# Early-fusion transformer and LSTM experts on 8 cores: batch 0 alone goes ahead of the attention loop, two batches' later stages move into it

## The chip, the cores and the metric

The kernel runs on the 8 cores of one Trainium2 chip. Every core runs the same program on its own 90 query tokens and computes keys and values of all tokens for itself; the cores exchange nothing. The metric is the device time in microseconds of the slowest core, lower is better. A core has TensorE (PE), VectorE (DVE), ScalarE (ACT), GpSimd (POOL) and SyncE (SP); DMAs are issued from SP and from ACT, and each of the two has a queue of its own. The trace gives two clock levels that the throttle grants to TensorE, shown as 1.00 (2.4 GHz) and 0.50 (1.2 GHz).

## The reference, cut to what matters

```
tokens = einsum(patches, W) + b                     # 4 images, 196 patches of 588 values -> 128
h0  = concat([cls + pos, tokens + pos, text])       # 4 batches x (1 + 196 + 512) = 709 tokens of 128
n1  = layernorm(h0)
q, k, v = split(n1 @ w_qkv)                         # 8 heads of 16
att = softmax(q k^T * scale + bias[clip(i - j)]) v
x   = layernorm(n1 + att @ w_out)                   # then an MLP with gelu, residual, layernorm
h1  = h0 + layernorm(x + mlp(x))
logits = layernorm(h1) @ router_w ; top 2 of 8 experts
out = h1 + sum of 2 weighted LSTM experts           # a scan over the 4 batches as time steps
```

(The residual layout is shortened; what the change touches is everything from the patches to the first softmax.)

## The kernel before, in words

`front_phase` does the embedding, the normalisation, the projections and the attention; `expert_phase` does the LSTM experts. Order is written out by hand: each engine has one fixed instruction stream, and semaphores make it wait for the others.

**Ahead of the loop**, for each batch b: `embed(b)` on PE multiplies the image patches by the weights (30 matmul instructions, L900). `text_stats(b)` and `sum_tokens(b)` on DVE take the statistics of the text rows, add the position table to the embedded rows out of PSUM and finish mean and variance (L781, L769 to L772, L108, L112). `own_text(b)` on POOL (L680) adds the position of the core's own rows. `norm_terms(b)` on POOL makes the reciprocal deviation (L122) and a shift (L715). `apply(b)` on ACT (L564, four tiles) and on DVE (L789, three tiles) write the normalised tokens `n1`. PE transposes them (`turn_dense`, L922), ACT copies them to `xT` (`copy_tokens`, L590), PE projects keys, queries (`project_dense`, L926, L930) and values (L936), ACT writes the high part of keys and queries (`keep_dense`, L581, L573), DVE the low part (`low_dense`, L797, L805), SP stacks both by DMA into `kS` (`stack_keys`, L529), POOL spreads the queries over heads (`spread_queries`, L701) and keeps the core's own rows (`keep_own`).

PE's stream before is: `embed` 0, 1, 2, 3, `turn_dense(0)`, `project_dense(0)`, `turn_dense(1)`, `project_dense(1)`, `scores(0)`, loop.

**The loop** runs over n. Four batches times six score tiles of 120 rows make N = 24 tiles. In iteration n, PE does `scores(n+1)` (L1005), one piece, and `turn(n-2)` (L1017, transposes of the probabilities). From n = 5 on, every third iteration also has `values` (L1033), and the one after it `sums` (L1044), which waits for `copy_out` on ACT (L646). DVE does `bias_logits(n)` (L834), the copy of a turned half (L862) and what is due of a piece; ACT does the copy of the other half (L640), the exponential (L656) and the copy of the piece. A **piece** is a sixth of the work of batch 2 or 3: transposes in two parts, keys in two parts, values in two parts. Before there are 12 pieces, at n = 0 to 11. The order on ACT within an iteration is: copy of the turned half, exponential, piece, `copy_out`.

```
scores(0)
for n in range(N + TURN_LAG + 2):
    if n + 1 < N:
        scores(n + 1)
    if n < PIECES_N:
        project_piece(n)
    ...
    if TURN_LAG <= n < N + TURN_LAG:
        turn(n - TURN_LAG)
```

After the loop come a closing MLP per pair of batches and the experts, which the change does not touch.

Of the kernel before, what the change touches and what calls it, by code (L numbers as in the profile page):

```python
# [22 lines left out]
P = 128  # L23
CORES = 8
B = 4
# [61 lines left out]
def every_partition(ap, n):  # L87
    return bass.AP(tensor=ap.tensor, offset=0, ap=[[0, P], [1, n]])
# [107 lines left out]
def mlp_outer(pe, keep, c, S, bank, gr):  # L196
# [5 lines left out]
    ins.then_inc(S["m2_psum"], 1)  # L202

# [174 lines left out]
def front_phase(nc, d, keep, c, C, ps, loads):  # L378
# [5 lines left out]
    with ExitStack() as ctx:  # L384
# [12 lines left out]
            weights_in patches_early vectors_early ident_in cols_in rows_in heads_in qkv_in  # L397
# [3 lines left out]
            kq_psum q_hi_ready k_hi_ready k_lo_ready piece_psum piece_copied lo_pieces  # L401
# [25 lines left out]

        DENSE = 2
        TURN_A, TURN_B, KEYS_A, KEYS_B, VALUES_A, VALUES_B = PIECES = range(6)
        PIECES_N = (B - DENSE) * len(PIECES)  # L430
        CUT = BANK // P

        turn_banks, kq_banks, v_banks = (ps[:, n * BANK:(n + 2) * BANK] for n in (2, 4, 6))
# [4 lines left out]
        def piece(f):  # L438
            return DENSE + f // len(PIECES), f % len(PIECES)

        def piece_bank_no(f):
            return 6 if f in (1, 3) else 7
# [5 lines left out]
        def at_piece(b, kind):  # L448
            return (b - DENSE) * len(PIECES) + kind
# [12 lines left out]

        def tokens_psum(b, t):

            first = (0, 2 * BANK, 3 * BANK)[t] if b == 0 else (b % 2) * BANK + t * HID
            return ps[:, first:first + HID]
# [34 lines left out]

        @block.sync
        def _(sp):
# [28 lines left out]
            stack_keys(0)  # L532
            stack_keys(1)
# [18 lines left out]
        def _(act):  # L552
            act.dma_start(patches[:, 0, EARLY, :], d["patches"][0][:, EARLY, :]).then_inc(S["patches_early"], 16)
            act.dma_start(patches[0:LAST_ROWS, 0, PCH - 1, :], d["patches"][0][0:LAST_ROWS, PCH - 1, :]).then_inc(patches_in[0], 16)
            for b in range(1, B):
                load_patches(act, b)
# [30 lines left out]
            def copy_tokens(b):  # L587

                act.wait_ge(S["n1_turned"], b + 1)
                act.activation(xT[:, b % 2, :], turn_banks[:, 0:PLACES * P], ACT.Copy).then_inc(S["xT_ready"], 1)  # L590

            def keep_dense(b):

                act.wait_ge(S["kq_psum"], b + 1)
                keep_keys(b, kq_banks[:, 0:TE], 0, TE).then_inc(S["k_hi_ready"], 1)
                keep_queries(b, kq_banks, TPAD).then_inc(S["q_hi_ready"], 1)
# [33 lines left out]
            copy_values(0)  # L630
            keep_dense(1)
            copy_values(1)
            apply(3)
            act.wait_ge(S["tokens_psum"], B)
# [13 lines left out]
            for n in range(N + TURN_LAG + 2):  # L648
# [9 lines left out]
                if n < PIECES_N:  # L658
                    read_piece(n)
# [8 lines left out]
        def _(pool):  # L668
# [23 lines left out]
            def spread_queries(b):  # L692
# [67 lines left out]
        def _(dve):  # L760
            dve.memset(s["logits"][:, :, T:TPAD], 0.0)
# [38 lines left out]
            def low_queries(b, bank, first):  # L800
# [3 lines left out]
                for g in range(GROUPS):  # L804
                    dve.scalar_tensor_tensor(s["qT_lo"][:, b % 2, g, :], bank[:, first + g * P:first + g * P + NQ],  # L805
# [64 lines left out]
            for n in range(N + TURN_LAG + 3):  # L870
# [7 lines left out]
                if n < PIECES_N:  # L878
                    low_piece(n)
# [705 lines left out]
```

## Time and profile before

| | |
|---|---|
| median of 3 runs | 196.7 us (196.56 to 196.97) |
| the profiled execution, its own time | 196.43 us |
| its span, slowest core (core 0) | 194.3 us |
| spans of the 8 cores | 190.1 to 194.3 us |
| PE busy | 168.0 us (86%) |
| DVE, ACT, POOL busy | 123.7, 115.3, 76.0 us |
| mean granted TensorE clock, core 0 | 0.956 (core 2: 0.991) |

The span is the time between the first and the last instruction in the trace. The profiled execution took 2.1 us more than its span. Matmuls are pipelined: a row's duration covers the group from first start to last end, and the ends are modelled.

### The profile page before, as it was taken

To read this page: it belongs to the slowest core of one execution; us is meant where nothing else is said; L and a number is where in the kernel's file an instruction comes from. 1 tells how busy PE (TensorE), PEld (TensorE's weight loads), DVE (VectorE), ACT (ScalarE), POOL (GpSimd) and SP (SyncE) were. 2 spreads that over 40 slices of the span, in tenths; PEclk is the share of its full clock that TensorE was granted. 3 is DMA by queue.
4 is the path that set the end of the run, shared out by engine and by line. 5 is a ranking of instruction groups with operands and counts; after the bars stand their busy time and mean duration, and the time that the engine had idled before them with its cause. 6 is when DMAs were issued, how large, how long until landed. Compare 5 with 4: busy or idle time off the path is not lost. (4 is left out here: it accounts for less than half of the span.)

```text
span 194.3 us, 4432 instructions; the slowest of 8 cores (190.1 to 194.3 us)
## 1 busy us (share of the span) xinstructions
PE 168.0 (86%) x1503; PEld 150.1 (77%) x1503; DVE 123.7 (64%) x443; ACT 115.3 (59%) x314; POOL 76.0 (39%) x164
## 2 busy tenths in 40 slices
PE   0798973979799899989885999879799999999993
PEld 0698962867687788868774998768698888999991
DVE  4006877274856778796676705777849799956443
ACT  0200376496584777478922698657458788756561
POOL 0012857780510092241222424746436365334231
PEclk9999999699999999999998559999879999999999
DMA  6999996574720579800000000000000000000000
GB/s 182 246 302 285 226 280 155 125 170 124 206 62 3 135 241 393 250 3 3 0 3 0 2 3 2 0 0 3 0 0 0 5 7 6 3 0 10 0 3 21
DMA packets 7272, 16.81 MB, mean 87 GB/s; under 512 B 1746, under 2 KB 3426, under 8 KB 6994
## 3 DMA queue, kind: packets, MB, share of 16 engines
q1 hardware_dynamic: 6290, 14.11, 25.8%
q10 hardware_dynamic: 960, 2.43, 4.4%
q8 instruction: 12, 0.20, 0.4%
q14 instruction: 10, 0.08, 0.1%
HBM read 13.44 MB, written 0.18 MB: 70 GB/s over the span
## 5 line engine op out<-in xcount | busy, mean ns | idle before, releaser
L1207 ACT ACTIVATE e_gate<-ps,k_b 128x181 f32<-128x181 f32 (+3 forms) x120 | 39.0, 377 | 18.1 <-PE ps L1406 16.8
L1406 PE MATMUL ps<-k_n2T,k_Wi 128*128 128x90 f32 (+1 forms) x240 | 45.1, 287 | 0.0
L1406 PEld LDWEIGHTS ps<-k_n2T,k_Wi 128*128 128x128 f32 x240 | 41.7, 212 | 0.2
L1405 PE MATMUL ps<-e_start,k_Wh 128*128 128x181 f32 (+1 forms) x128 | 34.4, 351 | 2.6 <-DVE e_start L1311 2.6
L1266 POOL TENSOR_TENSOR e_ig<-e_gate 128x181 f32<-128x181 f32 (+2 forms) x24 | 11.3, 471 | 34.4 <-ACT e_gate L1207 34.4
L1405 PEld LDWEIGHTS ps<-e_start,k_Wh 128*128 128x128 f32 x128 | 20.1, 198 | 5.1 <-DVE e_start L1311 3.5
L900 PE MATMUL ps<-f_w_tok,f_shared 128*128 128x128 f32 (+5 forms) x120 | 17.5, 316 | 6.6 <-DMA f_w_tok<-in_tok_W 6.0
L656 ACT ACTIVATE f_logits<-f_logits,f_top 120x709 f32<-120x709 f32 x18 | 16.0, 887 | 10.8 <-DVE f_top L834 10.7
L900 PEld LDWEIGHTS ps<-f_w_tok,f_shared 128*128 128x128 f32 (+5 forms) x120 | 16.7, 196 | 7.2 <-DMA f_w_tok<-in_tok_W 6.4
L834 DVE CUSTOM_DVE_ANT_0 f_logits<-ps,f_bias 120x709 f32<-120x709 f32 x18 | 15.9, 894 | 3.6 <-issue 3.6
L1005 PE MATMUL ps<-f_kS,f_q_hi 128*120 128x512 f32 (+1 forms) x48 | 17.5, 365 | 0.6 <-DVE f_top L834 0.4
L1017 PE MATMUL ps<-k_ident,f_logits 120*128 120x120 f32 x108 | 14.8, 268 | 2.8 <-DVE f_shared L862 1.8
L564 ACT ACTIVATE k_Wi<-k_Wh,f_shift,f_rstd 128x128 f32<-128x128 f32 x16 | 6.6, 485 | 16.4 <-POOL f_shift L715 16.4
L862 DVE COPY f_shared<-ps 128x360 f32<-128x360 f32 x24 | 12.7, 530 | 4.5 <-PE ps L1017 4.1
L1017 PEld LDWEIGHTS ps<-k_ident,f_logits 120*128 120x128 f32 x108 | 11.6, 141 | 5.0 <-DVE f_shared L862 2.5
L1005 PE MATMUL ps<-f_kS,f_q_lo 128*120 128x512 f32 (+1 forms) x48 | 14.2, 332 | 0.0
L488 POOL TENSOR_TENSOR f_oT<-f_oT,f_inv 128x90 f32<-128x90 f32 x7 | 2.6, 364 | 27.6 <-DVE f_inv L868 27.6
L1423 PE MATMUL ps<-k_Wo,e_hs 128*90 128x128 f32 x64 | 12.1, 280 | 1.1 <-POOL e_hs L1275 1.0
L1405 PE MATMUL ps<-e_state,k_Wh 128*128 128x90 f32 x64 | 12.1, 271 | 0.0
L640 ACT ACTIVATE f_shared<-ps 128x360 f32<-128x360 f32 x24 | 11.2, 466 | 1.1 <-PE ps L1017 1.0
L781 DVE BATCH_NORM_STATS2 f_stats<-k_Wh 128x6 f32<-128x128 f32 x16 | 3.5, 279 | 12.8 <-DMA k_Wh<-in_text 12.7
L1327 DVE TENSOR_TENSOR e_state<-e_gate,e_tc 128x181 f32<-128x181 f32 (+1 forms) x16 | 7.5, 468 | 6.3 <-ACT e_tc L1214 5.9
(155 smaller groups left out, 360.5 us busy)
## 6 DMA issues: line engine op xcount, KB each, us to landing
k_Wi<-in_Wi SPq DMA_DIRECT2D x1, 2048.0 KB, 8.2
k_Wh<-in_Wh SPq DMA_DIRECT2D x1, 2048.0 KB, 14.2
f_bias<-in_bias SPq DMA_DIRECT2D x6, 332.3 KB, 17.5
f_shared<-in_patches ACTq DMA_DIRECT2D x3, 574.0 KB, 9.8
k_Wh<-in_text SPq DMA_DIRECT2D x4, 384.0 KB, 14.6
f_kS<-f_k_hi SPq DMA_DIRECT2D x8, 177.5 KB, 2.9
f_kS<-f_k_lo SPq DMA_DIRECT2D x8, 177.5 KB, 3.2
k_w_mlp<-in_w_mlp SPq DMA_DIRECT2D x2, 256.0 KB, 3.6
```

Of the source, the lines that this page charges most:

```text
L640: act.activation(probs_at(n, 0), turned_at(0), ACT.Copy).then_inc(S["turned_act"], 1)
L656: act.activation(logits_at(n)[:, 0:T], logits_at(n)[:, 0:T], ACT.Exp, bias=s["top"][:, n:n + 1], scale=-1.0).then_inc(S["exp_done"], 1)
L834: dve.tensor_tensor_reduce(logits_at(n)[:, 0:T], scores_at(n)[:, 0:T], s["bias"][:, n % RT, :], -1.0, HIGHEST, ALU.add, ALU.min, s["top"][ ...
L862: dve.tensor_copy(probs_at(n, 1), turned_at(1)).then_inc(S["turned_dve"], 1)
L900: return pe.matmul(tokens_psum(b, t)[0:m, :], patches[0:rows, b, k, first:first + m], w_tok[0:rows, k, :], start=k == 0, stop=k == PCH - 1)
L1005: ins = pe.matmul(scores_at(n)[:, x:y], q, s["kS"][:, g, b % RING, x:y], start=part == "q_hi", stop=part == "q_lo")
L1017: ins = pe.transpose(turned_at(half)[:, t, :], logits_at(n)[:, k0:k0 + P], keep["ident"][0:ROWS, 0:ROWS])
L1207: act.activation(gate(u, g), gate_psum(u, g), ACT.Tanh if g == GG else ACT.Sigmoid, bias=keep["b"][:, UNITS[u][1], g:g + 1]).then_inc(S["g ...
L1266: pool.tensor_tensor(s["ig"][:, rank(u) % 2, 0:WIDTH[st]], gate(u, IG), gate(u, GG), ALU.mult).then_inc(S["ig_ready"], 1)
L1405: pe.matmul(out, keep["Wh"][:, e, cols], begin(u, H), start=True, stop=False)
L1406: ins = pe.matmul(out[:, 0:x.shape[1]], keep["Wi"][:, e, cols], x, start=st == 0, stop=True)
L1423: ins = pe.matmul(y, s["hs"][:, e, st, :], keep["Wo"][:, e, :], start=False, stop=e == E - 1)
```

## The change

What it does:

1. PE's order. `embed(0)`, `embed(1)`, `turn_dense(0)`, keys and queries of batch 0, `embed(2)`, values of batch 0, `turn_dense(1)`, `scores(0)`, keys and queries of batch 1, then the loop, with `embed(3)` in iteration 0.
2. Pieces. The values of batch 1 become two pieces ahead of the twelve; the fourteen pieces stand at n = 1 to 14. PSUM banks are given out anew for this.
3. DVE, ACT and POOL are ordered to match: `apply(2)` and `low_dense(1)` at n = 1, `text_stats(3)` and `sum_tokens(3)` at n = 2, `apply(3)` at n = 6 (on ACT too, between the piece and `copy_out`), `keep_dense(1)` on ACT at n = 0. `norm_terms(0)` on POOL goes ahead of `own_text(1)`. The low part of the queries gets a semaphore of its own, and DVE writes the low keys first.
4. Loads. Text 0 and 2 go to ACT's queue (text 0 ahead of image 1), SP's queue is shortened, the `rows` table is loaded for 90 partitions rather than 128, two of six bias tiles stay ahead of the first stacking DMAs and four go behind them.
5. Fills. 20 matmuls of zeros (128x512, bf16) on PE: ten before `embed(0)`, ten after it. DVE clears their operand first.

```diff
+def keep_busy(pe, keep, bank, n):
+    for _ in range(n):
+        pe.matmul(bank, keep["still"][:, 0:P], keep["still"][:], start=True, stop=True)
...
         DENSE = 2
+        FIRST_PIECE = 1
+        PIECES = [(1, VALUES_A), (1, VALUES_B)] + [(b, kind) for b in range(DENSE, B) for kind in range(6)]
...
@@ sync
             sp.dma_start(add, d["add"]).then_inc(S["vectors_early"], 16)
-            load_text(sp, 0)
             sp.dma_start(keep["ident"][:], d["ident"]).then_inc(S["ident_in"], 16)
-            load_text(sp, 1)
...
-            load_text(sp, 2)
+            load_text(sp, 1)
+            load_bias(sp, 0)
+            load_bias(sp, 1)
             load_text(sp, 3)
-            sp.dma_start(keep["rows"][:], every_partition(d["rows"], ROWS_N)).then_inc(S["rows_in"], 16)
-            for i in range(RT):
-                sp.dma_start(s["bias"][:, i, :], d["bias"][:, i, :]).then_inc(bias_in[i], 16)
             stack_keys(0)
+            for i in range(2, RT):
+                load_bias(sp, i)
             stack_keys(1)
...
@@ scalar
-            for b in range(1, B):
-                load_patches(act, b)
+            load_text(act, 0)
+            load_patches(act, 1)
+            load_patches(act, 2)
+            load_text(act, 2)
+            load_patches(act, 3)
+            act.dma_start(keep["rows"][0:NQ, :], every_partition(d["rows"], NQ, ROWS_N)).then_inc(S["rows_in"], 16)
...
             apply(0)
             copy_tokens(0)
-            apply(1)
             keep_dense(0)
-            apply(2)
-            copy_tokens(1)
+            apply(1)
             copy_values(0)
-            keep_dense(1)
-            copy_values(1)
-            apply(3)
+            copy_tokens(1)
...
+                if n == 0:
+                    keep_dense(1)
+                if 0 <= n - FIRST_PIECE < PIECES_N:
+                    read_piece(n - FIRST_PIECE)
+                if n == 1:
+                    apply(2)
+                if n == 6:
+                    apply(3)
...
@@ gpsimd
             own_text(0)
+            norm_terms(0)
             own_text(1)
-            norm_terms(0)
             norm_terms(1)
             own_text(2)
+            spread_queries(0)
+            norm_terms(2)
             keep_own(0)
...
@@ vector
+            dve.memset(keep["still"][:], 0.0).then_inc(S["still_ready"], 1)
...
             text_stats(0)
             sum_tokens(0)
+            apply(0)
             text_stats(1)
             sum_tokens(1)
+            apply(1)
+            low_dense(0)
             text_stats(2)
             sum_tokens(2)
...
+                if n == 1:
+                    apply(2)
+                    low_dense(1)
+                if n == 2:
+                    text_stats(3)
+                    sum_tokens(3)
+                if n == 6:
+                    apply(3)
...
@@ tensor
-            for b in range(B):
-                embed(b)
+            pe.wait_ge(S["still_ready"], 1)
+            keep_busy(pe, keep, ps[:, 7 * BANK:8 * BANK], 10)
+            embed(0)
+            keep_busy(pe, keep, ps[:, 7 * BANK:8 * BANK], 10)
+            embed(1)
             turn_dense(0)
             project_dense(0)
+            embed(2)
+            values_dense(0)
             turn_dense(1)
+            scores(0)
             project_dense(1)
-            scores(0)
             for n in range(N + TURN_LAG + 2):
                 if n + 1 < N:
                     scores(n + 1)
-                if n < PIECES_N:
-                    project_piece(n)
+                if n == 0:
+                    embed(3)
+                if 0 <= n - FIRST_PIECE < PIECES_N:
+                    project_piece(n - FIRST_PIECE)
```

`values_dense(b)` is the last line of the old `project_dense`, behind waits for both low parts (its banks are those of batch 0's keys). The first piece in bank 7 waits for `tokens_read` of all four batches (it holds `embed(3)`'s result), `embed(3)` for the values of batch 0.

## Rows read from the trace of the kernel before

**Rows 1.** Page, granted clock in tenths in 40 slices of 4.86 us.
```profile
PEclk9999999699999999999998559999879999999999
```

**Rows 2.** Stretches of core 0: us, busy by engine, granted clock, DMA share, GB/s.
```profile
29.80:33.30 3.50, 0.14 (x2) 0.08 (x1) 3.02 (x16) 3.15 (x6) 2.52 (x6) 1.00 0.72 153
33.30:38.30 5.00, 4.81 (x20) 3.97 (x21) 1.39 (x6) 1.46 (x4) 4.33 (x6) 0.66 0.43 109
```

**Rows 3.** PE in order of time, core 0, up to the loop: start, us, what, idle before.
```profile
5.46 2.93 PE L900 MATMUL ps<-f_w_tok,f_shared 128*128 128x128 f32 x12 [5.46 <-DMA f_w_tok<-in_tok_W]
8.97 7.72 PE L900 MATMUL ps<-f_w_tok,f_shared 128*128 128x128 f32 x48 [0.58 <-DMA f_w_tok<-in_tok_W]
17.27 6.85 PE L900 MATMUL ps<-f_w_tok,f_shared 128*128 128x128 f32 x60 [0.56 <-DVE k_Wh L772]
23.95 0.93 PE L922 MATMUL ps<-k_ident,k_Wi 128*128 128x128 f32 x7
25.89 1.46 PE L926 MATMUL ps<-k_Wi,f_w_qkv 128*128 128x512 f32 x4 [1.01 <-ACT k_Wi L590]
...
27.60 1.53 PE L936 MATMUL ps<-f_w_qkv,k_Wi 128*128 128x128 f32 x12
...
33.25 1.99 PE L926 MATMUL ps<-k_Wi,f_w_qkv 128*128 128x512 f32 x4 [3.35 <-DVE f_k_lo L797]
...
38.31 0.46 PE L1005 MATMUL ps<-f_kS,f_q_hi 128*120 128x512 f32 x1 [0.20 <-DMA f_kS<-f_k_lo]
38.61 0.39 PE L1005 MATMUL ps<-f_kS,f_q_lo 128*120 128x512 f32 x1
```

**Rows 4.** POOL in order of time, core 0.
```profile
13.79 1.00 POOL L674 TENSOR_TENSOR k_Wh<-k_Wh,k_Wi 128x384 f32<-128x384 f32 x1 [12.89 <-DMA k_Wi<-in_add]
...
19.00 0.45 POOL L680 TENSOR_TENSOR k_Wh<-k_Wh 90x128 f32<-90x128 f32 x1 [2.85 <-DMA k_Wh<-in_text]
...
19.86 1.52 POOL L122 TENSOR_TENSOR f_rstd<-f_veps,f_minus_half 128x7 f32<-128x7 f32 x1
```

**Rows 5.** DVE in order of time, core 0.
```profile
15.67 0.87 DVE L781 BATCH_NORM_STATS2 f_stats<-k_Wh 128x6 f32<-128x128 f32 x4 [12.14 <-DMA k_Wh<-in_text]
...
17.87 0.58 DVE L112 BATCH_NORM_AGGREGATE f_mom<-f_stats 128x2 f32<-128x6 f32 x7
...
32.16 0.95 DVE L797 SCALAR_TENSOR_TENSOR f_k_lo<-ps,k_cols,f_k_hi 128x710 fp32r<-128x710 f32 x1
```

**Rows 6.** ACT in order of time, core 0.
```profile
21.77 1.65 ACT L564 ACTIVATE k_Wi<-k_Wh,f_shift,f_rstd 128x128 f32<-128x128 f32 x4 [15.67 <-POOL f_shift L715]
24.92 0.92 ACT L590 ACTIVATE k_Wi<-ps 128x896 f32<-128x896 f32 x1 [1.50 <-PE ps L922]
```

**Rows 7.** DMA issues by small windows: KB each, us from issue to landing.
```profile
f_shared<-in_patches ACTq DMA_DIRECT2D x1, 574.0 KB, 7.1
...
k_Wh<-in_text SPq DMA_DIRECT2D x1, 384.0 KB, 12.3
...
f_kS<-f_k_hi SPq DMA_DIRECT2D x1, 177.5 KB, 2.6
```

**Rows 8.** PE in order of time, idle before a batch of matmuls: core 7, then core 6.
```profile
17.55 8.48 PE L900 MATMUL ps<-f_w_tok,f_shared 128*128 128x128 f32 x60 [2.93 <-DVE k_Wh L772]
...
17.52 3.54 PE L900 MATMUL ps<-f_w_tok,f_shared 128*128 128x128 f32 x30 [2.04 <-DVE k_Wh L772]
```

**Rows 9.** PE in order of time, core 0: first matmul of scores 2, 4, 7, 13, 16.
```profile
40.67 0.49 PE L1005 MATMUL ps<-f_kS,f_q_hi 128*120 128x512 f32 x1 [0.35 <-DVE f_top L834]
...
44.86 0.47 PE L1005 MATMUL ps<-f_kS,f_q_hi 128*120 128x512 f32 x1
...
54.01 0.49 PE L1005 MATMUL ps<-f_kS,f_q_hi 128*120 128x512 f32 x1
...
70.14 0.50 PE L1005 MATMUL ps<-f_kS,f_q_hi 128*120 128x512 f32 x1
...
75.47 0.50 PE L1005 MATMUL ps<-f_kS,f_q_hi 128*120 128x512 f32 x1
```

More of the change, by code:

```diff
@@ L84, in starts, with every_partition @@
     return [round(c * (T - NQ) / (CORES - 1)) for c in range(CORES)]
[L87 to L88 removed]
+def every_partition(ap, rows, n):
+    return bass.AP(tensor=ap.tensor, offset=0, ap=[[0, rows], [1, n]])
 def allocate(nc, ctx, spec, prefix):
@@ L428, in front_phase @@
         DENSE = 2
-        TURN_A, TURN_B, KEYS_A, KEYS_B, VALUES_A, VALUES_B = PIECES = range(6)
-        PIECES_N = (B - DENSE) * len(PIECES)
+        FIRST_PIECE = 1
+        TURN_A, TURN_B, KEYS_A, KEYS_B, VALUES_A, VALUES_B = range(6)
+        PIECES = [(1, VALUES_A), (1, VALUES_B)] + [(b, kind) for b in range(DENSE, B) for kind in range(6)]
+        PIECES_N = len(PIECES)
         CUT = BANK // P
-        turn_banks, kq_banks, v_banks = (ps[:, n * BANK:(n + 2) * BANK] for n in (2, 4, 6))
+        v_banks = ps[:, 6 * BANK:8 * BANK]
         TURN, AV = 4 * BANK, 6 * BANK
@@ L461, in wait_piece_read, with turn_banks, kq_banks @@
                 engine.wait_ge(S["k_lo_ready"], b + 1)
+        def turn_banks(b):
+            first = (4, 2)[b] * BANK
+            return ps[:, first:first + 2 * BANK]
+        def kq_banks(b):
+            first = (6, 4)[b] * BANK
+            return ps[:, first:first + 2 * BANK]
         def tokens_psum(b, t):
-            first = (0, 2 * BANK, 3 * BANK)[t] if b == 0 else (b % 2) * BANK + t * HID
+            first = (0, 2 * BANK, 3 * BANK)[t] if b == 0 else (None, 1, 0, 7)[b] * BANK + t * HID
             return ps[:, first:first + HID]
@@ L500, in load_text, with load_bias @@
             queue.dma_start(h0[:, b, 1:PLACES, :], d["text"][b]).then_inc(text_in[b], 16)
+        def load_bias(queue, i):
+            queue.dma_start(s["bias"][:, i, :], d["bias"][:, i, :]).then_inc(bias_in[i], 16)
         @block.sync
@@ L912, in embed @@
                     pe.wait_ge(patches_in[b], 32)
-                    if b >= 2:
-                        pe.wait_ge(S["tokens_read"], b - 1)
+                    if b == 2:
+                        pe.wait_ge(S["tokens_read"], 1)
+                    if b == 3:
+                        pe.wait_ge(S["v_ready"], 1)
                     for t, (first, m) in tiles:
@@ L953, in project_dense, with values_dense @@
                     pe.wait_ge(S["qkv_in"], 32)
-                else:
-                    pe.wait_ge(S["k_lo_ready"], b)
-                keys(b, kq_banks, 0, BANK)
-                keys(b, kq_banks[:, BANK:2 * BANK], BANK, TE)
-                queries(b, kq_banks, TPAD).then_inc(S["kq_psum"], 1)
-                if b >= 1:
-                    pe.wait_ge(S["v_ready"], b)
+                bank = kq_banks(b)
+                keys(b, bank, 0, BANK)
+                keys(b, bank[:, BANK:2 * BANK], BANK, TE)
+                queries(b, bank, TPAD).then_inc(S["kq_psum"], 1)
+            def values_dense(b):
+                pe.wait_ge(S["k_lo_ready"], b + 1)
+                pe.wait_ge(S["q_lo_ready"], b + 1)
                 project_values(b, v_banks, 0, NT).then_inc(S["v_psum"], 1)
@@ L966, in project_piece @@
                 before = piece_before(f)
-                if before is None:
-                    pe.wait_ge(S["v_ready"], DENSE)
+                if before is None and piece_bank_no(f) == 7:
+                    pe.wait_ge(S["tokens_read"], B)
+                elif before is None:
+                    pe.wait_ge(S["v_ready"], 1)
                 else:
@@ L993, in scores @@
                 if n == 0:
-                    pe.wait_ge(S["tokens_read"], B)
+                    pe.wait_ge(S["tokens_read"], 3)
                 if n == 1:
@@ L1485, in build @@
         keep = allocate(nc, ctx, {
+            "still": ([P, BANK], BF16),
             "ident": ([P, P], F32), "ident_b": ([P, P], BF16), "cols": ([P, COLS_N], F32), "rows": ([P, ROWS_N], F32),
```

79 lines of the change are left out of this document (36 added, 43 removed).

## Prediction, made before the changed kernel was run

> **What bounds the kernel now.** I read the granted clock by slices first [rows 1], then stretches [rows 2], then each engine in order of time [rows 3 to 6, 9]. Up to 16.7 us everything waits for loads. Batch 0's statistics start at 15.67, when text 0 lands [rows 5], although its embedding is long done; the position tables, which they also need, are summed only at 13.79 + 1.00 = 14.79 [rows 4]. From 17.27 to 38.31 PE works but stands three times: 0.56, 1.01 and 3.35 us [rows 3]. The last is a hand-over: PE waits for DVE's low keys (L797, begun 32.16 [rows 5]), and after it the clock is lower (0.66 on average over 5 us [rows 2]). In the loop PE runs one fixed stream. From scores 13 to scores 16, three iterations almost free of pieces, take 75.47 - 70.14 = 5.3 us; the six iterations with the pieces of batch 3, from scores 7 to scores 13, take 70.14 - 54.01 = 16.1 [rows 9]. So a shift of scores 16 is passed on to the end; what counts is PE's standing time and its clock ahead of it.
>
> **The new front, step by step** (core 0).
>
> *Start of batch 0.* The tables stay where they are in SP's queue: ready at 14.8. Text 0 takes the place of a 574 KB piece that landed at 1.63 + 7.1 = 8.7 [rows 7], so it is there. Statistics start at 14.85 rather than 15.67: 0.8 gained. POOL's `norm_terms(0)` no longer stands behind `own_text(1)`, which ended at 19.45 waiting for text 1 [rows 4], while the moments were done at 18.45 [rows 5]: 1.0 gained less hand-over. ACT's `apply(0)` moves from 21.77 to about 20.05, ends at 21.7 [rows 6], and `turn_dense(0)` starts at 21.75, no longer behind two embeddings: 2.2 before the 23.95 of now [rows 3].
>
> *DMAs.* The tables could come later: text 0 (384 KB) and image 1 (574) now stand on ACT's queue where image 1 and its 90 KB rest stood, 294 KB more if whatever was issued earlier were served first. At the lowest rate that the rows show, 153 GB/s [rows 2], that is 2.0 us at most, and all of it would be on the path. I take 0: the 384 KB text, issued at 3.23 behind the tables, took 12.3 us, ACT's 574 KB, issued at 1.63 with less ahead, 7.1 [rows 7], so each queue drains its own list, and SP's is unchanged up to the tables. The Trainium skill, "DMA: Bandwidth & Descriptors", section "Queues, rings and completion order", has each engine alternate between the queues packet by packet; by that the tables are not later, and by service in order of issue they would be.
>
> *What this leaves PE without.* 60 instructions take 6.85 us, so one `embed` is 3.4 [rows 3]. Embeddings 2 and 3 filled 17.27 to 23.95. Now nothing stands between `embed(1)` and `turn_dense(0)`. Embedding 0 can end near 11 (data at 8.97 [rows 3]); fill two: a 512-column matmul starts 0.30 us after its predecessor at the upper level (38.31 to 38.61 [rows 3]), ten are 3.0, up to 6.0 at the lower; `embed(1)` ends at 17.5 (16.7 as now, if fills cost nothing; 20.5 at worst). So both fills, and DVE's clearing of their operand, cost nothing: their cover is the 1.3 to 5 us before 21.75. "TensorE: Matmul & The Clock Gate" of the Trainium skill, section "Wait — 56ns, not 53.3ns?", gives 427 and 216 ns for such a matmul at the two levels; by it they take 4.3 and 2.2 us, hidden too.
>
> *The clock.* PE then stands for about 4.3 us (1.3 to 5.1). Core 7 stood 2.93 and ran 60 instructions in 8.48 instead of 6.85: 1.6 lost. Core 6 stood 2.04 and lost nothing (30 in 3.54) [rows 8]. Core 0 stood 3.35 and its four key matmuls took 1.99 instead of 1.46 [rows 3], its next 5 us averaging 0.66: 5.0 x 0.34 = 1.7 lost [rows 2]. So I expect the restart at 21.75 at the lower level. Price: transposes and projection wholly at it add 0.9 + 1.9 = 2.8 at most; nothing at least. I take 2.1, between the 1.6 and 1.7 seen and the 2.8: this stand is longer than theirs, and the 1.0 that PE waits for ACT's copy delays its recovery.
>
> *To scores 2.* Without that price: transposes to 22.7, copy 0.92 [rows 6], keys and queries 23.7 to 25.6 (25.89 to 27.76 now, 1.87), `embed(2)` to 28.9, values 0 (1.5) to 30.3, `turn_dense(1)` 0.9, `scores(0)` at 31.2, in step with the low keys' stack (low keys ready at 27.9, second issue 0.6 later, 2.6 to land [rows 7]: 31.1). ACT's two copies after it, then keys 1 from 32.2 to 34.0, scores 1 (0.75), `embed(3)` 3.4: `scores(2)` at 38.1. With the price: 40.2, against 40.67 now [rows 9]. The lead at `scores(0)` is large (33.3, with the price, against 38.31) and is paid back by `project_dense(1)` (1.9) and `embed(3)` (3.4), which now stand behind it.
>
> *Scores 2 to 4.* The piece with half of batch 1's values waits for `tokens_read` of four batches, and that stands on DVE behind `bias_logits(2)` (0.9), four statistics (0.87 [rows 5]) and three additions (0.7): until 43.6. Everything of PE queues behind it. `scores(4)` starts at 44.7, against 44.86 now: level, but with three pieces of batch 2 (two transposes, keys A) still to do that are done now.
>
> *Scores 4 to 10*: the six pieces of batch 2, at the same places in the values/sums cycle as those of batch 3 now between scores 7 and 13, so 16.1 us as theirs [rows 9]. Added: `apply(3)` on ACT at n = 6, 1.65 us [rows 6], ahead of `copy_out(0)`, for which `sums(0)` waits with all of PE behind it. Missing: the 0.5 of a `sums`. 16.1 + 1.65 - 0.5 = 17.2, so `scores(10)` at 61.9 (bounds 16.1 and 17.8 for the stage).
>
> *Scores 10 to 16*: the pieces of batch 3, 16.1: `scores(16)` at 78.0, against 75.47 [rows 9]. **2.5 later.** From there both run the same stream. Wi and Wh are loaded later by some 7 us, ahead of an expert phase 30 us away. The lower clock of slices 23 and 24 [rows 1], behind the loop, stays. The cores' differences shrink at the front, which changes the slowest little.
>
> Sum against the profiled execution's own time: 196.43 + 2.5 = 198.9 us. The median of the runs shown is 0.3 above that execution; with it the sum would be 199.2, and I stay at 198.9.
>
> **The rivals.**
>
> *Clock held* (12%): the second fill ends later or the loads do, PE stands under 2.5 us and restarts at the upper level, as core 6 did. Then the 2.1 is not lost: 196.8, 0.4 later, no change that can be told. Against it: the stand is 4.3 in my sum, and the second fill would have to end 2 us later.
>
> *The moved work is swallowed* (22%, the other side): `scores(1)` starts at 36.0 against 39.0 (0.7 behind 38.31 [rows 3]), 3.0 ahead. What is moved behind it is 3.4 (`embed(3)`) + 1.4 (values 1) + 1.1 (`apply(3)`, less the missing `sums`) = 5.9. Where more than 3.0 of these 5.9 fall into stands of PE that exist anyway, the kernel is faster; where 4.5 do, by 1.5: 194.9. For it: the key pieces are hand-overs from PE to ACT to DVE, and PE stands in them: scores 4 to 13 take 25.3 us, three more times 5.3 are 15.9, and the PE work of the nine pieces in between (transposes 0.9, keys 1.9, values 1.5, and 2.4 of the batch before) is 6.7, so 2.7 are stands [rows 3, 9]. Against it: 2.7 is less than 3.0, and PE's order is fixed, so that work hides only where PE would wait at that very place, and `embed(3)` stands in iteration 0.
>
> *Slow restart, slower still* (within the 66%): all of the projection and part of `embed(2)` at the lower level, or the tables late: 3.1 to 4 later, 199.5 to 200.4.
>
> **How the numbers follow.** Later as forecast: 66%, its own range 197.4 to 200.3. Clock held: 12%, 196.3 to 197.1. Swallowed: 22%, 194 to 196.3. A measurement of this kernel tells about 0.2% (0.4 us) from no change: a part of "clock held" falls on either side of that, hence faster 0.24, same 0.10, slower 0.66. The range 195.2 to 200.4 leaves out a part of the swallowed case and the far tail.
>
> **What would show it.** `turn_dense(0)` at 21.3 to 22.2 after a stand of 3 us or more; a granted clock near 0.5 in 22 to 26; `scores(0)` at 31 to 34 but `scores(2)` at 39.5 to 41; a wait of PE's second piece on DVE's `tokens_read`; a wait of 2 us or more of `sums(0)` on ACT's `copy_out` near 56; `scores(16)` 2 to 3 us later than 75.47. It is wrong if PE's stand before 21.75 is short, if `scores(2)` comes before 38.5, or if the iterations with pieces get shorter than 2.7 us on average.

## The result, and the profile of the changed kernel

The changed kernel takes **204.5 us** (median of 10 runs, 203.16 to 206.49) against 196.6 (194.79 to 198.41, 10 runs) for the kernel before on the same chips: ratio **1.041, interval 1.037 to 1.046**. It is slower, as forecast, but by 8 us instead of 2.5. Medians in us are of all runs; ratios and intervals leave out runs in which one die's cores were slower at a lower clock. The profiled execution took 205.0 us; its slowest core is core 1, and the rows below are of that core. First its page: span, and the granted clock in 40 slices of 5.1 us (before: [rows 1]).

```profile
span 203.2 us, 4474 instructions; the slowest of 8 cores (198.1 to 203.2 us)
...
PEclk9999769699999999999999757999969999999999
```

The clock now falls twice ahead of the loop on this core, instead of once. PE in order of time up to `scores(0)`, with the idle time before each group (before: [rows 3]):

```profile
1.18 4.36 PE L209 MATMUL ps<-k_still 128*128 128x512 bf16 x10 [1.18 <-DVE k_still L791]
...
11.36 2.32 PE L209 MATMUL ps<-k_still 128*128 128x512 bf16 x10
13.87 3.57 PE L936 MATMUL ps<-f_w_tok,f_shared 128*128 128x128 f32 x30 [0.20 <-DMA f_shared<-in_patches]
22.28 1.64 PE L960 MATMUL ps<-k_ident,k_Wi 128*128 128x128 f32 x7 [4.83 <-issue]
24.93 2.73 PE L964 MATMUL ps<-k_Wi,f_w_qkv 128*128 128x512 f32 x4 [1.01 <-ACT k_Wi L614]
27.45 1.00 PE L968 MATMUL ps<-k_Wi,f_w_q 128*128 128x90 f32 x4
28.25 3.97 PE L936 MATMUL ps<-f_w_tok,f_shared 128*128 128x128 f32 x30
34.69 1.67 PE L974 MATMUL ps<-f_w_qkv,k_Wi 128*128 128x128 f32 x12 [2.47 <-DVE f_qT_lo L836]
36.15 1.70 PE L960 MATMUL ps<-k_ident,k_Wi 128*128 128x128 f32 x7
37.68 0.75 PE L1044 MATMUL ps<-f_kS,f_q_hi 128*120 128x512 f32 x1
```

Two stands, 4.83 and 2.47 us, and slow matmuls behind each (transposes 1.64 and 1.70 us, 0.93 before). The stretches of core 1, columns as in [rows 2], show the clock behind them:

```profile
22.30:24.90 2.60, 1.62 (x7) 1.22 (x7) 0.00 (x0) 0.92 (x1) 0.00 (x0) 0.52 0.97 221
24.90:28.50 3.60, 3.57 (x9) 2.54 (x10) 2.37 (x14) 0.00 (x0) 0.45 (x1) 0.50 0.46 129
...
34.70:39.00 4.30, 4.30 (x23) 3.88 (x24) 2.46 (x17) 1.73 (x2) 2.92 (x4) 0.66 0.60 125
```

DVE in order of time says what the second stand waits for (before: [rows 5]):

```profile
15.23 0.87 DVE L812 BATCH_NORM_STATS2 f_stats<-k_Wh 128x6 f32<-128x128 f32 x4 [11.43 <-POOL k_Wh L699]
...
20.09 0.86 DVE L820 TENSOR_SCALAR k_Wi<-k_Wh,f_mom,f_rstd 128x128 f32<-128x128 f32 x3 [2.08 <-POOL f_rstd L122]
26.07 0.87 DVE L812 BATCH_NORM_STATS2 f_stats<-k_Wh 128x6 f32<-128x128 f32 x4 [5.12 <-DMA k_Wh<-in_text]
...
30.89 2.34 DVE L820 TENSOR_SCALAR k_Wi<-k_Wh,f_mom,f_rstd 128x128 f32<-128x128 f32 x3 [2.05 <-POOL f_rstd L122]
33.16 0.94 DVE L828 SCALAR_TENSOR_TENSOR f_k_lo<-ps,k_cols,f_k_hi 128x710 fp32r<-128x710 f32 x1
...
42.72 1.77 DVE L820 TENSOR_SCALAR k_Wi<-k_Wh,f_mom,f_rstd 128x128 f32<-128x128 f32 x3
...
62.25 3.24 DVE L915 CAST k_ident_b<-k_ident 128x128 bf16<-128x128 f32 x1
```

DVE idles 5.12 us for text 1, which is there only at 26.0 (at about 19.0 on core 0 of the kernel before [rows 4]). Batch 1's statistics and norm then stand ahead of batch 0's low keys in DVE's fixed order, so the low keys begin at 33.16. They are ready at 34.1. SP then issues the two DMAs that stack them, and the second, issued at 34.6, took 2.9 us: it landed at 37.5, and `scores(0)` starts at 37.68. That the stack is what lets `scores(0)` go shows on core 0, where PE had no second fall of the clock and was ready early:

```profile
36.40 0.47 PE L1044 MATMUL ps<-f_kS,f_q_hi 128*120 128x512 f32 x1 [0.62 <-DMA f_kS<-f_k_lo]
```

And one group of instructions has two durations: the apply (L820) takes 0.86 us at 20.09, 2.34 at 30.89 and 1.77 at 42.72. The cast, 0.22 us where it stands alone (experiment 5), takes 3.24. GpSimd in order of time:

```profile
31.77 1.38 POOL L731 TENSOR_TENSOR f_q_hi<-f_qT_hi,f_head_of 128x720 fp32r<-128x720 f32 x1
...
42.51 1.39 POOL L731 TENSOR_TENSOR f_q_hi<-f_qT_hi,f_head_of 128x720 fp32r<-128x720 f32 x1 [0.84 <-ACT f_qT_hi L597]
...
62.67 1.39 POOL L731 TENSOR_TENSOR f_q_hi<-f_qT_hi,f_head_of 128x720 fp32r<-128x720 f32 x1
64.02 1.39 POOL L731 TENSOR_TENSOR f_q_lo<-f_qT_lo,f_head_of 128x720 fp32r<-128x720 f32 x1
```

The long applies end at 33.23 and 44.49, 0.1 and 0.6 us after GpSimd's spreads (33.15 and 43.90); the cast ends at 65.49, GpSimd at 65.41. In the loop, PE again (before: [rows 9]):

```profile
44.80 0.48 PE L1044 MATMUL ps<-f_kS,f_q_hi 128*120 128x512 f32 x1
...
48.21 0.71 PE L974 MATMUL ps<-f_w_qkv,k_Wi 128*128 128x128 f32 x4 [0.93 <-DVE k_Wh L803]
49.30 0.47 PE L1044 MATMUL ps<-f_kS,f_q_hi 128*120 128x512 f32 x1
...
61.20 0.43 PE L1084 MATMUL ps<-f_oT,f_head_sum 128*128 128x90 f32 x2 [2.46 <-ACT f_oT L665]
...
66.56 0.53 PE L1057 MATMUL ps<-k_ident,f_logits 120*128 120x120 f32 x3 [1.27 <-DVE f_shared L884]
68.08 0.49 PE L1044 MATMUL ps<-f_kS,f_q_hi 128*120 128x512 f32 x1
...
84.21 0.49 PE L1044 MATMUL ps<-f_kS,f_q_hi 128*120 128x512 f32 x1
```

These are scores 2, 4, 10 and 16 with three waits between them. `scores(16)` is 84.21 - 75.47 = 8.7 us later than before (slowest core against slowest core; 7.4 between the medians of the eight cores); the spans differ by 8.9. All of the loss is in the front and the first iterations. The landing of text 1 is a matter of two queues. DMA packets moved between 14 and 21 us, by queue (q10 is ACT's, q1 is SP's; packets, MB, share of the 16 engines' time):

```profile
q10 hardware_dynamic: 549, 1.44, 69.5%
q1 hardware_dynamic: 632, 0.52, 31.9%
```

Similar numbers of packets, but 2.8 times the bytes: ACT's average 2.6 KB, SP's 0.8. Between 7 and 14 us it is 491 packets and 1.47 MB against 470 and 0.53 MB. "DMA: Bandwidth & Descriptors" of the Trainium skill, section "Queues, rings and completion order", says that an engine alternates between its queues packet by packet; these counts agree with that. So a queue of small packets (here the identity, the weights, the columns) gets few bytes, and what stands behind them is late. In its own queue, behind the tables, text 1 now has fewer bytes ahead of it than before (64 + 192 + 128 + 4.5 + 2 = 390 KB against 384 + 64 = 448), but five loads of one packet per partition, 640 packets, instead of two, 256.

### The profile page after: what moved, and what is told of

Same layout as the page of the kernel before. It is cut to its first block and busy times, and to the rows that moved or that the text cites. A ratio compares the mean times of both kernels' runs of the same rounds, so it can differ in the third digit from the quotient of the medians.

```text
span 203.2 us, 4474 instructions; the slowest of 8 cores (198.1 to 203.2 us)
## 1 busy us (share of the span) xinstructions
PE 174.0 (86%) x1523; PEld 150.9 (74%) x1523; DVE 129.3 (64%) x444; ACT 115.4 (57%) x315; POOL 76.0 (37%) x164
## 5 line engine op out<-in xcount | busy, mean ns | idle before, releaser
L1044 PE MATMUL ps<-f_kS,f_q_hi 128*120 128x512 f32 (+1 forms) x48 | 18.0, 375 | 0.0
L936 PEld LDWEIGHTS ps<-f_w_tok,f_shared 128*128 128x128 f32 (+5 forms) x120 | 14.0, 169 | 3.9 <-DMA f_w_tok<-in_tok_W 3.2
L936 PE MATMUL ps<-f_w_tok,f_shared 128*128 128x128 f32 (+5 forms) x120 | 14.8, 281 | 2.4 <-DMA f_shared<-in_patches 1.6
L1044 PEld LDWEIGHTS ps<-f_kS,f_q_hi 128*120 128x120 f32 x48 | 9.0, 187 | 2.1 <-issue 0.2
```

What stands on the lines that cost most here:

```text
L936: return pe.matmul(tokens_psum(b, t)[0:m, :], patches[0:rows, b, k, first:first + m], w_tok[0:rows, k, :], start=k == 0, stop=k == PCH - 1)
L1044: ins = pe.matmul(scores_at(n)[:, x:y], q, s["kS"][:, g, b % RING, x:y], start=part == "q_hi", stop=part == "q_lo")
```

## The experiments

The theory at this point: the excess over the forecast comes from text 1, late behind the small loads (to `scores(2)`), and from the cast that GpSimd's spreads hold up (scores 4 to 10). Rivals: the clock behind the first stand alone, the fills, ACT's order at n = 6. Ratios are against the kernel before; the changed kernel has 1.041.

**1. Text 1 early.** On SP, behind the identity and ahead of the weights.

```
 sp.dma_start(keep["ident"][:], d["ident"]) ...
+load_text(sp, 1)
 sp.dma_start(s["w_qkv"][:], d["w_qkv"]) ...
-load_text(sp, 1)
```

> The changed kernel with one load moved: text 1 stands behind the identity in SP's queue, as it did before the change, and not behind two weights, two small tables. Theory L (late text 1): DVE, which stands before batch 1's statistics until 26.1, starts them near 20.5; its low keys of batch 0 are ready near 30.5 instead of 34.0; PE's stand of 2.5 us at the values of batch 0 is gone, scores 0 starts near 34; 3 to 4.5 us less, 200 to 201.5. Theory K (the clock): the restart at 22 at 1.2 GHz is what costs, the load only shifts a stand; at most 1 us less, 203.5 or more.

Measured: 202.3 us, ratio 1.025 [1.017, 1.032]. DVE, core 4, now waits for ACT's queries, not for text 1:

```profile
26.16 1.00 DVE L820 TENSOR_SCALAR k_Wi<-k_Wh,f_mom,f_rstd 128x128 f32<-128x128 f32 x3 [2.05 <-POOL f_rstd L122]
30.43 0.96 DVE L828 SCALAR_TENSOR_TENSOR f_k_lo<-ps,k_cols,f_k_hi 128x710 fp32r<-128x710 f32 x1 [3.28 <-ACT f_qT_hi L597]
```

PE no longer stands before the values (33.18), `scores(0)` is at 35.20 instead of 37.68. The second stand and the second fall of the clock hang on text 1. It is worth 2.3 us by the medians, and the interval lies clear of the changed kernel's [1.037, 1.046].

**2. Low keys of batch 0 first on DVE.** Text 1 stays late, `low_dense(0)` is put ahead of batch 1's statistics.

```
 apply(0)
+dve.wait_ge(S["cols_in"], 16)
+low_dense(0)
 text_stats(1)
 sum_tokens(1)
 apply(1)
-dve.wait_ge(S["cols_in"], 16)
-low_dense(0)
```

> The changed kernel with DVE's low keys and queries of batch 0 ahead of the statistics of batch 1; text 1 as late as in it. Theory L: it is only DVE's order behind the late text that holds up batch 0, so scores 0 comes 2.5 to 4 us earlier, though batch 1's normalisation is finished later (34 or so) and keeps turn_dense(1) waiting; total 1 to 3 us less, 201.5 to 203.5. Theory K: within 0.5 us of 204.5.

Measured: 210.7 us, ratio 1.069 [1.063, 1.076]: 6 us slower than the changed kernel. DVE now waits 9.14 us for ACT's queries, and everything of batch 1 comes after that: PE stands 6.52 us before `turn_dense(1)`, at 39.95, and the apply of batch 1 takes 3.69 us, until both of GpSimd's spreads (37.08 to 39.81) are over. The wait was not removed but put ahead of more work.

**3. A third fill** of 18 matmuls between `embed(1)` and `turn_dense(0)`.

```
 embed(1)
+keep_busy(pe, keep, ps[:, 7 * BANK:8 * BANK], 18)
 turn_dense(0)
```

> The changed kernel with 18 more matmuls of zeros between embed(1) and turn_dense(0), about 4 us at 2.4 GHz, ending near 21.5 just ahead of the 22.3 at which turn_dense(0) starts. The granted clock should stay 1.00 at 22 to 28. Theory K: 2.5 us or more less, 202 or less. Theory L: keys and queries come 2 us earlier but the low keys wait for DVE behind text 1 all the same, so 0 to 0.7 us less; the second stand of PE even becomes longer.

Measured: 205.9 us, ratio 1.048 [1.041, 1.054]: no gain. PE, core 0:

```profile
21.75 0.95 PE L960 MATMUL ps<-k_ident,k_Wi 128*128 128x128 f32 x7 [0.54 <-issue]
23.71 1.46 PE L964 MATMUL ps<-k_Wi,f_w_qkv 128*128 128x512 f32 x4 [1.01 <-ACT k_Wi L614]
...
33.70 2.90 PE L974 MATMUL ps<-f_w_qkv,k_Wi 128*128 128x128 f32 x12 [4.77 <-DVE f_qT_lo L836]
```

The first restart is now at the upper level (0.95 and 1.46, as in [rows 3]), and what it saves turns into a longer wait for the low keys (4.77 instead of 2.47), behind which the clock falls all the same.

**4. No fills.** Both calls of `keep_busy` left out.

> The changed kernel without the 20 matmuls of zeros. They lie in PE's standing time: within 0.4 us of 204.5. Embeddings 0 and 1 run partly at 1.2 GHz and end 17 to 18 instead of 17.4, still 4 us ahead of turn_dense(0). If the fills had held back embeddings or loads, it would be 0.5 us or more faster.

Measured: 205.7 us, ratio 1.041 [1.033, 1.049]. The fills cost nothing and bring nothing: the embedding of batch 0 is slower without them (its matmuls 5.28 us on core 7), but still ends before the patches of batch 1 are there.

**5. The cast early**, behind `apply(0)`.

```
 apply(0)
+dve.wait_ge(S["ident_in"], 16)
+dve.tensor_copy(keep["ident_b"][:], keep["ident"][:])
 ...
 if n == 7:
-    dve.wait_ge(S["ident_in"], 16)
     dve.wait_ge(S["rows_in"], 16)
-    dve.tensor_copy(keep["ident_b"][:], keep["ident"][:])
```

> The changed kernel with DVE's cast of the identity to bf16 (0.22 us before, 3.24 us in it, while GpSimd ran without a break) moved from iteration 7 to behind apply(0), where GpSimd stands. If the cast is held up by GpSimd and holds up PE's turn(6) behind DVE's copy: 0.22 us there, PE's 1.27 us stand at 65.3 gone, 1.2 to 1.7 us less, 202.8 to 203.3. If the time of the cast is hidden or of another cause: within 0.4 of 204.5.

Measured: 203.3 us, ratio 1.033 [1.027, 1.038]: 1.2 us by the medians, but the interval touches the changed kernel's. The cast takes 0.22 us at 19.52, and PE's wait of 1.27 on the copy behind it is gone. PE, core 7, the slowest:

```profile
59.39 0.63 PE L1084 MATMUL ps<-f_oT,f_head_sum 128*128 128x90 f32 x2 [2.46 <-ACT f_oT L665]
...
61.08 1.95 PE L974 MATMUL ps<-f_w_qkv,k_Wi 128*128 128x128 f32 x8
```

The stage from scores 4 to scores 10, which the cast was to shorten, still took 66.38 - 47.48 = 18.9 us here, and 18.8 to 18.9 on six of the eight cores. Behind the stand of 2.46 us for the sums the granted clock was 0.62 and 0.53 in 59 to 63, and the eight matmuls of the values took 1.95 us instead of the 1.07 at the upper level. On the two cores whose clock stayed at 1.00 (0 and 4) the stage took 17.3. So the cast's wait and the lower clock behind the stand hide one another, and the slowest core is ahead of the changed kernel's because its `scores(0)` came at 36.68 instead of 37.68, not because of the cast.

**6. Copy of the sums first.** ACT does `copy_out(0)` ahead of `apply(3)`.

```
+if n >= G_TILES + TURN_LAG + 1 and (n - TURN_LAG - 1) % G_TILES == 0:
+    copy_out((n - TURN_LAG - 1) // G_TILES - 1)
 if n == 6:
     apply(3)
-if n >= G_TILES + TURN_LAG + 1 and (n - TURN_LAG - 1) % G_TILES == 0:
-    copy_out((n - TURN_LAG - 1) // G_TILES - 1)
```

> The changed kernel with ACT's copy_out(0) ahead of apply(3) in iteration 6. As forecast the 1.65 us of apply(3) keep PE from sums(0) (2.46 us of standing before L1084). If that stand costs the time, it falls below 1 us and the kernel gains 1 to 1.7 us: 202.8 to 203.5. If PE stands there anyway for DVE (bias and copies stand behind apply(3) of DVE), the wait moves to the next turn and the gain is under 0.5 us.

Measured: 204.6 us, ratio 1.041: no gain. PE, core 0:

```profile
58.19 0.43 PE L1084 MATMUL ps<-f_oT,f_head_sum 128*128 128x90 f32 x2 [0.94 <-ACT f_oT L665]
...
65.06 0.53 PE L1057 MATMUL ps<-k_ident,f_logits 120*128 120x120 f32 x3 [2.18 <-DVE f_shared L884]
```

The wait of the sums falls from 2.46 to 0.94, and the one behind the cast grows from 1.27 to 2.18, with 0.33 new in front of it. The cast ends when GpSimd does, so PE meets it anyway: the stage from scores 4 to scores 10 takes 66.72 - 47.80 = 18.9 us here, 18.8 to 19.9 on the eight cores.

**7. GpSimd behind the applies.** The spreads of batches 0 and 1 also wait until DVE has applied the norm to the next batch.

```
 if b < DENSE:
     pool.wait_ge(S["q_hi_ready"], b + 1)
+    pool.wait_ge(S["normed"], b + 2)
```

> The changed kernel, and GpSimd begins to spread the queries of batch 0 only when VectorE has applied the norm to batch 1 (batch 1 likewise behind batch 2). In the changed kernel the apply of batch 1 starts at 30.89 and takes 2.34 us, and ends with GpSimd's first spread (31.77 to 33.15); of batch 2 it took 1.77 us. Theory (the spread holds VectorE's tensor_scalar up): the apply of batch 1 takes under 1.1 us, the low halves are ready about 33 instead of 34.1, PE stands under 1.8 us instead of 2.47 before the values of batch 0, scores(0) starts about 1 us earlier, and the time is 202.5 to 204.5. Rival (this apply is slow by itself at this place, for instance because of ScalarE or of the loads): it still takes over 1.8 us, and the time is the changed kernel's or above it, since GpSimd only starts later.

Measured: 203.95 us, ratio 1.035 [1.028, 1.043]. DVE, core 6 (lines are one further down):

```profile
31.10 1.00 DVE L821 TENSOR_SCALAR k_Wi<-k_Wh,f_mom,f_rstd 128x128 f32<-128x128 f32 x3 [2.05 <-POOL f_rstd L122]
...
40.84 0.86 DVE L821 TENSOR_SCALAR k_Wi<-k_Wh,f_mom,f_rstd 128x128 f32<-128x128 f32 x3
```

1.00 and 0.86 instead of 2.34 and 1.77, at the same place with the same data and ScalarE's apply beside it: it is GpSimd that holds DVE up. In experiments 1 and 13, where the apply of batch 1 ran ahead of the spreads, it took 1.00 us too. `scores(0)` starts at 36.45, 1.2 earlier, `scores(16)` 1.8 earlier (82.41). The intervals of the two ratios overlap, so what it is worth in the total is not settled; the mechanism is.

**8. Text 1 early and the third fill.** The edits of 1 and 3.

> Text 1 early and the third fill together. Now that low keys wait for the high keys and no longer for text 1, the clock is on the path: turn_dense(0) 0.93 instead of 1.73 us, keys and queries 1.9 instead of 3.5 us, so the low keys 2.4 us earlier and 1.5 to 2.5 us less than with text 1 alone (202.3): 199.8 to 200.8. If the clock at the restart is hidden even so: within 0.5 of 202.3.

Measured: 200.2 us, ratio 1.022 [1.015, 1.029]. The fill that alone brought nothing is now worth about 2 us by the medians against experiment 1, but the two intervals overlap, so the total alone does not settle it. The traces speak for it: `scores(0)` starts at 32.7 instead of 34.5 and `scores(16)` at 78.6 instead of 81.3, by the medians of the eight cores. With text 1 in time, the clock behind the first stand is on the path.

**9. Four mends.** The edits of 1, 3, 5 and 6.

> Text 1 early, the third fill, the cast early and copy_out(0) ahead of apply(3). If the four costs stand one behind another on PE's stream, their gains add: 204.5 less 2.3, 2, 1.2 and 1.3 is 197.7, within 1 us. If they hide one another, 199.5 or more. It would beat the kernel before (196.6) under neither.

Measured: 199.0 us, ratio 1.013 [1.009, 1.017]. Of 8 us, 5.5 are back. PE, core 2:

```profile
53.45 0.43 PE L1084 MATMUL ps<-f_oT,f_head_sum 128*128 128x90 f32 x2 [0.94 <-ACT f_oT L665]
...
56.16 0.53 PE L1057 MATMUL ps<-k_ident,f_logits 120*128 120x120 f32 x3 [0.33 <-DVE f_shared L886]
```

With the cast and the copy of the sums both moved, the clock stays at 1.00 and the stage from scores 4 to scores 10 takes 59.44 - 43.07 = 16.4 us, on all eight cores; with either alone the slowest core needed 18.9. The profiled execution was the fastest of the four (196.9 us): in it `scores(2)` is at 38.55, ahead of the 40.67 of before, and `scores(16)` level with it (75.51 against 75.47): the stage between them is 2.2 us longer than before. When `scores(2)` starts, 14 pieces are still to be done, 11 in the kernel before.

**10. The embeddings in the waits**, nothing else: batch 2 ahead of `turn_dense(0)`, batch 3 between queries and values of batch 0.

```
 embed(1)
+embed(2)
 turn_dense(0)
 project_dense(0)
-embed(2)
+embed(3)
 values_dense(0)
 ...
-if n == 0:
-    embed(3)
```

> The changed kernel with only the embeddings moved: the third stands ahead of the turn of batch 0, where PE stands 4.83 us, and the fourth between the queries and the values of batch 0, where it stands 2.47 us; the stretch inside the loop that held the fourth (3.5 us) is empty. All loads, and the late text 1, are as they were. Theory (what the front costs is the waits for text 1 and for the tables; work that fills them is free): scores(0) starts within 1 us of 37.7, scores(2) 2.5 to 3.5 us before its 44.80, the time falls 2 to 4 us to 200.5 to 202.5. Rival (VectorE and ScalarE set the pace from scores(2) on, as the sums' wait of 2.46 us and the wait for the cast show): scores(2) comes earlier, but scores(16) within 1 us of 84.21 and the time above 203.5.

Measured: 203.7 us, ratio 1.032 [1.023, 1.040]. `scores(2)` came at 42.69, 2.1 earlier, although `scores(0)` was later (39.23): batch 3's embedding waited 1.80 us for DVE to read its bank, and text 1 was still late. `scores(16)` was 1.4 us earlier (82.80). Both theories missed a part: the moved work was not free where it was put, and the pace of the loop did not take all of the gain back. A small gain at most (0.9 us by the medians), and not told apart from none: the intervals overlap.

**11. The same with the mends** (1, 5 and 6, no third fill).

> The same two embeddings in the waits, with text 1 loaded early, the cast of the identity early and the copy of the sums ahead of the norm of batch 3, and without the third fill. With these mends and the third fill the time was 198.98 and scores(2) stood at 38.55. Theory: the third embedding takes the third fill's place, the fourth leaves the loop, scores(2) starts at 35 to 36, and the time is 195 to 197.5, at or below the kernel before. Rival (the pieces' handoffs set the pace in the loop): PE's stands grow by what is saved, time 198 to 200. A second rival: the third embedding pushes the turn of batch 0 later because the patches of batch 2 land late (17.3 us in the changed kernel, so it should not).

Measured: 196.8 us, ratio 0.999 [0.994, 1.003]: as the kernel before. But `scores(2)` stood at 39.63 on the slowest core, not at 35 to 36 (35.80 on core 0). PE, core 4:

```profile
25.92 2.71 PE L964 MATMUL ps<-k_Wi,f_w_qkv 128*128 128x512 f32 x4 [2.12 <-DMA f_w_q<-in_w_q]
```

It waits for the weights, which text 1 now stands in front of; so did cores 1, 3 and 7, and none does in experiment 14, where text 1 is on the other queue. On core 0, without that wait, `scores(0)` starts at 32.73 instead of 36.45.

**12. All loads as before.** Every load in the order and on the queue of the kernel before.

> The changed kernel with every load in the order and on the queue of the kernel before (the rows still for the leading partitions only). Text 0 and 1 then stand early on SP's queue, the patches alone on ScalarE's. Theory (of the order of the loads only text 1's place matters): as the kernel that moved text 1 alone, 202.3, so 201 to 203.5, with the low keys of batch 0 near 30.4 instead of 34.0. Rival (the early text 0 on the second queue was worth something to the tables and the turn of batch 0): the turn of batch 0 starts over 1 us later than 22.3, and the time is 204 or more. Rival on the other side: the early text 2 and bias orders cost as well, and the time falls below 200.5.

Measured: 205.6 us, ratio 1.047 [1.038, 1.057]. The theory missed, its first rival held. DVE, core 1:

```profile
17.51 0.87 DVE L809 BATCH_NORM_STATS2 f_stats<-k_Wh 128x6 f32<-128x128 f32 x4 [13.70 <-DMA k_Wh<-in_text]
```

The statistics of batch 0 wait for text 0 until 17.51 (15.23 in the changed kernel), and `turn_dense(0)` starts at 24.57. The turn starts 2.3 us later than in the changed kernel on this core and by the medians of the eight cores (24.0 against 21.7): that is what text 0's new place is worth, and about what text 1's costs. Why the statistics of batch 0 start 0.8 us later here than in the kernel before, whose loads stand in the same order (17.0 against 16.1 by the medians of the cores), no run shows.

**13. Text 1 on ACT's queue**, behind the patches of batch 2; otherwise the changed kernel. Experiment 12 had left open whether its place in SP's queue or the bytes ahead of it on both queues make it late.

```
 load_patches(act, 2)
+load_text(act, 1)
 load_text(act, 2)
```

> The changed kernel with text 1 alone moved: from SP's queue, behind the weights and the small loads (landed at 26.05), to ScalarE's, behind the patches of batch 2 (landed about 17.3). The bytes ahead of it on both queues together are nearly the same. Theory (SP's queue moves few bytes while its small packets are served, about 0.4 MB in the time in which ScalarE's moves 1.3 MB): text 1 lands at 19 to 21.5, the weights of the queries as before near 21, low keys 30 to 31 instead of 33.2, and the time is that of the kernel with text 1 early on SP's queue or a little less, 201 to 203. Rival (the bytes ahead set the landing, whatever the queue): text 1 still lands after 24 and the time stays within 1 us of 204.5.

Measured: 202.6 us, ratio 1.028 [1.024, 1.032]. DVE, core 5:

```profile
20.81 0.86 DVE L812 BATCH_NORM_STATS2 f_stats<-k_Wh 128x6 f32<-128x128 f32 x4
...
29.90 0.96 DVE L828 SCALAR_TENSOR_TENSOR f_k_lo<-ps,k_cols,f_k_hi 128x710 fp32r<-128x710 f32 x1 [3.28 <-ACT f_qT_hi L597]
```

No idle time stands before the statistics of batch 1: text 1, issued at 5.49, took 14.4 us and was there at 19.9, 6 us earlier than on core 1 of the changed kernel. One thing my expectation overlooked: text 2 and the patches of batch 3 (1.05 MB) now come behind it. At the 280 GB/s that core 1's engines moved between 14 and 21 us in the changed kernel, that alone is 3.8 us (an estimate), so by bytes text 1 would be there at 22.2. It came 2.3 us before that. The run speaks for the packets, and for a share of the bytes in the order of issue it leaves room.

**14. All mends.** Experiment 11, with text 1 on ACT's queue as in 13 and GpSimd's waits as in 7.

> The kernel with the two embeddings in the waits, the cast early and the copy of the sums first (196.78 with text 1 early on SP's queue, where PE stood 1.4 to 2.1 us on two cores for the weights of the queries), now with text 1 on ScalarE's queue and GpSimd's spreads behind VectorE's applies. Theory: no core waits for the weights of the queries, the apply of batch 2 takes under 1.1 us instead of 1.92, the low keys of batch 1 and the piece behind them (a stand of 1.6 us) come about 1 us earlier, and the time is 194.5 to 196.3, below the kernel before. Rival (the slowest core's stands were not what sets the median, and what remains is the pieces' handoffs): within 0.5 us of 196.8.

Measured, 12 runs: **195.8 us, ratio 0.992 [0.987, 0.996]**: 0.8% below the kernel before. The interval is clear of 1, but the gain is small, and the interval overlaps that of experiment 11, so what its two moves add to that kernel is not settled in the total. The apply of batch 2 took 0.86 us at 38.93, the stand for batch 1's low keys fell from 1.62 to 0.56, and `scores(16)` started at 74.56, against 75.47 in the kernel before.

## Why the direction was right and the size wrong

*Start of batch 0: right.* Tables on DVE at 15.23 (forecast 14.85), `turn_dense(0)` at 22.28 (21.75) after a stand of 4.83 us (4.3). The tables were not late; the fills were hidden, as experiment 4 shows. Each fill took less than its price (4.36 and 2.32 us against 3.0 to 6.0). *The clock: right in kind, 0.8 short.* 0.50 to 0.52 in 22.3 to 28.5. The transposes lost 0.71 us, keys and queries 1.27 + 0.42, the embedding 0.47 (3.97 against 3.50 in experiment 3): 2.9, where I took 2.1 and had 2.8 as the bound. Only the first 2.4 of it lie ahead of the low keys; the embedding's 0.47 ended in a stand anyway.

*The step that failed is "To scores 2".* It had batch 0's low keys ready at 27.9, or 30.0 with the clock, from PE's and ACT's work alone, and `scores(0)` at 33.3. They were ready at 33.16 + 0.94 = 34.1. DVE's order, which the change writes, puts batch 1's statistics and norm ahead of them, and these need text 1. Text 1 moves behind four loads of SP's queue (both weights, the columns, the head pattern), and the DMA step priced that queue for the tables only ("SP's is unchanged up to the tables"), though it named the rule of alternating packets. Of the 4.1 us, 0.5 are the later start and 0.3 the clock beyond the 2.1 of the forecast: ACT's high parts were there at 29.87, so without batch 1 in front the low keys would have been ready near 30.8, as they were in experiment 13 (30.86). The other 3.3 are the wait behind batch 1, and 1.5 of them are the apply that took 2.34 us instead of 0.86 beside GpSimd's spread, a second thing that the step had at nothing (experiment 7 gave 1.2 of it back).

To `scores(2)`: 0.5 start + 0.3 clock + 3.3 low keys + 0.2 stack (3.4 from issue to landing, forecast 3.2) + 0.2 for `scores(0)` and the keys of batch 1 at the lower clock = 4.5; it came at 44.80, 4.6 after the 40.2 of the forecast. PE's stand of 2.5 us and the slow transposes behind it are the same delay seen from PE, and not a cost on top: the stack landed at 37.5 whatever PE's clock was. Experiments 1 and 13 show the cause by two different moves, 2.3 and 1.9 us by the medians.

*Scores 2 to 4: right*, 4.50 us against 4.5, with the wait for `tokens_read` (0.93) at its place. *Scores 4 to 10: 1.6 short.* The wait of `sums(0)` came (2.46; forecast 2 or more), but the stage took 68.08 - 49.30 = 18.8 and not 17.2. Two terms were at nothing here. The cast, which the change moves to n = 7, meets GpSimd's spreads, and 0.22 us became 3.24. And a stand of 2.46 us can be followed by the lower clock: it was so on six cores of the changed kernel, while core 1 and core 2 kept the upper level there and waited for the cast. Each alone costs the whole 1.6, so taking the cast away left 18.9 on six cores and gave 17.3, the forecast, only where the clock stayed up (experiment 5); taking ACT's 1.5 away left 18.9 too (6); and both together gave 16.4 on every core (9). Which of the two a core meets behind the same stand stays open.

*Scores 10 to 16: right*, 16.13 against 16.1.

Together: 2.5 as forecast + 4.6 + 1.6 = 8.7, the 8.7 by which `scores(16)` is later. The 2.5 itself is what is left over; no run measures it apart. Of the signs, `scores(0)` at 31 to 34 and `scores(2)` at 39.5 to 41 did not come (37.68 and 44.80), and the sense of the change was forecast right with a front that was 4.6 us too short. That is core 1, the slowest. On core 0, for which the forecast was worked out, text 1 came earlier, `scores(2)` was 2.5 late (42.69) and the stage from 4 to 10 1.7 too long (18.9): `scores(16)` at 82.19, 4.2 after the 78.0 of the forecast. Of the rivals, "clock held" did not occur, since the stand was long; "swallowed" did not either: the two stages that hold the moved pieces took what they were forecast to take, or longer. Experiment 3 also shows that with the clock held alone the time would not have been 196.8, because the low keys, not PE, were last.

## What to carry to other kernels

For each load that a change moves, follow it to its first reader and then down that engine's fixed order to the first result that PE waits for; a load is priced where that chain ends, not where it is issued. Before placing a load behind others, count the packets ahead of it, not only the bytes. And a stand on the path is worth filling only once nothing else ends later: the third fill was worth nothing alone and about 2 us after text 1 was in time. Two costs that hide one another look free one by one: the cast and the order of ACT at n = 6 took nothing off their stage on most cores when mended alone, and 2.4 us together. Four mends brought 5.5 of 8 us back; only with the embeddings moved into the waits did the reordering get level with the kernel before (experiment 11), and with text 1 on ACT's queue and GpSimd held back a little below it (14).

## What the runs showed of the hardware that I had not expected

DVE's tensor_scalar and cast, from SBUF to SBUF, stand still while GpSimd works without a break. The wait is not for one GpSimd instruction: the cast stood through three in a row (0.45, 1.39 and 1.39 us), and in experiment 2 an apply of 0.86 took 3.69 us. Other kinds beside a spread kept their time: the statistics of batch 2 took 0.86 us at 34.46, beside the spread of 34.62, and the low keys, which read PSUM, 0.95 at 41.62 in experiment 7, beside that of 41.85. "SBUF — State Buffer" of the Trainium skill, section "Who interferes with whom", says that copy, cast and tensor_scalar can take a port pair that GpSimd shares, that whoever issues first holds it for its whole instruction, and that the other blocks fully. The 3.24 us agree with the blocking; they add that the waiting DVE instruction was not let in between GpSimd's instructions.

With work in both queues, the 16 engines moved similar numbers of packets from each and very different amounts of bytes: 632 against 549 packets with 0.52 against 1.44 MB between 14 and 21 us, 470 against 491 with 0.53 against 1.47 MB between 7 and 14.
